# Graph attention over dense edge-count blocks: clip split between ScalarE and VectorE, denominators from added blocks

## The edit

ScalarE now makes two passes for each step: max(score/8 + 5, 0) from PSUM to SBUF, and, one step behind it, the exponential of that less 5, in place. The score banks are free after the first pass. VectorE makes one pass instead of two, min(., e^5) times the count. VectorE also adds masked blocks into two buffers, one step behind the mask, in six additions a group: blocks 0 and 2, 1 and 3, then 4 into the first; 5 and 7, 6 and 8, then 9 into the first. The denominator products read these two sums, twice a group instead of five times.

```diff
-                    pe.wait_ge(s_exp0, it - 1)
+                    pe.wait_ge(s_low, it - 1)
...
-            def denominators(it):
+            def denominators(g, half):
+
+                cn = CHUNKS[groups0[g][1]][1]
+                pe.wait_ge(s_acc, len(ADDS) * g + 3 + 3 * half)
+                if half == 0 and g >= 2:
                     pe.wait_ge(s_zb, g - 1)
                 for n in range(4):
-                    hh, odd = divmod(n, 2)
+                    hh, which = divmod(n, 2)
                     last = nc.tensor.matmul(ps[32 * n:32 * n + 32, 6 + g % 2, 0:cn], ones[0:B, 0:32],
-                                            probs[(it - 1 + odd) % RING][:, hh * cn:(hh + 1) * cn],
-                                            start=(i == 1), stop=(i == NB - 1))
+                                            added[which][:, hh * cn:(hh + 1) * cn], start=(half == 0), stop=(half == 1))
...
                 for n in (it + 1, it + 2):
                     if n < len(steps0):
                         scores(n)
+                if g >= 1 and i == 1:
+                    denominators(g - 1, 1)
                 weighted(it - 1)
                 weighted(it)
-                denominators(it)
+                if i == 5:
+                    denominators(g, 0)
...
+            def exps(it):
+                cn = CHUNKS[steps0[it][2]][1]
+                p = probs[it % RING][:, 0:2 * cn]
+                act.wait_ge(s_low, it + 1)
+                nc.scalar.activation(p, p, ACT.Exp, bias=negated_bound[0:B, :]).then_inc(s_exp0, 1)
+
             for it, (g, pr, c, i) in enumerate(steps0):
...
-                    act.wait_ge(s_den, (it - RING) // 2 + 1)
+                    act.wait_ge(s_acc, sums_reading(it - RING))
                 nc.scalar.activation(probs[it % RING][:, 0:2 * cn].rearrange("p (a b) -> p a b", a=2),
-                                     ps[0:B, 2 * (it % 2):2 * (it % 2) + 2, 0:cn], ACT.Exp, scale=SCALE).then_inc(s_exp0, 1)
+                                     ps[0:B, 2 * (it % 2):2 * (it % 2) + 2, 0:cn], ACT.Relu, bias=bound[0:B, :],
+                                     scale=SCALE).then_inc(s_low, 1)
+                if it >= 1:
+                    exps(it - 1)
...
+            def add_masked(it):
+
+                g, i = divmod(it, NB)
+                cn = CHUNKS[groups0[g][1]][1]
+                for n, (at, which, terms) in enumerate(ADDS):
+                    if at != i:
+                        continue
+                    left, right = ((it - i + j) % RING for j in (terms[0], terms[-1]))
+                    into = added[which][:, 0:2 * cn]
+                    dve.wait_ge(s_mask, it + 1)
+                    if g == 0 and n == 0:
+                        dve.wait_ge(s_cev, NB)
+                    if len(terms) == 1:
+                        dve.wait_ge(s_acc, len(ADDS) * g + n)
+                    elif which == 0 and (g or n):
+                        dve.wait_ge(s_den, 2 * g + (n > 2))
+                    nc.vector.tensor_tensor(into, into if len(terms) == 1 else probs[left][:, 0:2 * cn], probs[right][:, 0:2 * cn],
+                                            ALU.add).then_inc(s_acc, 1)
+
             for it, (g, pr, c, i) in enumerate(steps0):
...
                 dve.wait_ge(s_exp0, it + 1)
-                nc.vector.tensor_scalar(p, p, LO, HI, ALU.max, ALU.min).then_inc(s_clip, 1)
-                dve.wait_ge(s_clip, it + 1)
                 p = p.rearrange("p (a b) -> p a b", a=2)
                 many_heads = counts[:, i, c0:c0 + cn].rearrange("p (a b) -> p a b", a=1).to_broadcast([B, 2, cn])
-                nc.vector.tensor_tensor(p, p, many_heads, ALU.mult).then_inc(s_mask, 1)
+                nc.vector.scalar_tensor_tensor(out=p, in0=p, scalar=HI, in1=many_heads, op0=ALU.min,
+                                               op1=ALU.mult).then_inc(s_mask, 1)
+                if it >= 1:
+                    add_masked(it - 1)
```

More of the change, by code:

```diff
@@ L54 @@
 SCALE = DH ** -0.5
+CLIP = 5.0
 TABLE_ROWS = 128 * 12216
@@ L157, in graph_kernel @@
         bqs = view(s0 + 190, KT)
+        bound = view(s0 + 186, 1)
+        negated_bound = view(s0 + 187, 1)
         norm_steps = [sem(f"norm_{n}") for n in ("stats", "mean_var", "root", "inverse", "turned", "normed", "turned_stored")]
@@ L315, in ln0_gpsimd @@
             nc.gpsimd.memset(epst[:], EPS).then_inc(s_const, 1)
-            pool.wait_ge(s_const, 4)
+            nc.gpsimd.memset(bound, CLIP).then_inc(s_const, 1)
+            nc.gpsimd.memset(negated_bound, -CLIP).then_inc(s_const, 1)
+            pool.wait_ge(s_const, 6)
             nc.gpsimd.affine_select(out=ident[:], in_=ident[:], compare_op=ALU.not_equal, fill=1.0, base=0,
@@ L324, in ln0_gpsimd @@
                            allow_small_or_imprecise_dtypes=True).then_inc(s_const, 1)
-            pool.wait_ge(s_const, 8)
+            pool.wait_ge(s_const, 10)
         def ln0_vector(dve):
             nc.vector.memset(zeros, 0.0).then_inc(s_zero, 1)
-            dve.wait_ge(s_const, 8)
+            dve.wait_ge(s_const, 10)
             ln0_v(dve)
@@ L344, in ln0_tensor @@
         def ln0_tensor(pe):
-            pe.wait_ge(s_const, 8)
+            pe.wait_ge(s_const, 10)
             ln0_pe(pe)
@@ L349, in ln0_scalar @@
             load_x(act, h0, 1)
-            act.wait_ge(s_const, 8)
+            act.wait_ge(s_const, 10)
             ln0_s(act)
@@ L774, in graph_kernel @@
         assert Mem.probs + 2 * N + 4 * CHUNKS[0][1] + 16 + 512 <= Mem.pad
-        s_sc, s_exp0, s_clip, s_mask = (sem(n) for n in ("scores0", "exps0", "clipped0", "masked0"))
+        s_sc, s_low, s_exp0, s_mask = (sem(n) for n in ("scores0", "scores0_above_lower_bound", "exps0", "masked0"))
+        s_acc = sem("masked0_added")
         s_pv, s_den, s_zev, s_zc, s_zr, s_zw, s_zt, s_zb, s_norm = (sem(n) for n in (
@@ L780, in graph_kernel, with sums_reading @@
         s_bn0 = sem("bn0_mean_var")
-        LO, HI = 6.737946999085467e-03, 148.4131591025766
+        HI = 148.4131591025766
+        added = [view(a, 2 * CHUNKS[0][1], p=B) for a in (Mem.dinvB, Mem.turned)]
+        assert 2 * CHUNKS[0][1] <= N and Mem.turned + 2 * CHUNKS[0][1] <= Mem.zeros
+        ADDS = ((2, 0, (0, 2)), (3, 1, (1, 3)), (4, 0, (4,)), (7, 0, (5, 7)), (8, 1, (6, 8)), (9, 0, (9,)))
+        def sums_reading(it):
+            g, i = divmod(it, NB)
+            return len(ADDS) * g + [i in terms for _, _, terms in ADDS].index(True) + 1
         def pieces_of(cn):
@@ L833, in weighted @@
                 last.then_inc(s_pv, 1)
-            def denominators(it):
-                g, pr, c, i = steps0[it]
-                cn = CHUNKS[c][1]
-                if i == 1 and g >= 2:
+            def denominators(g, half):
+                cn = CHUNKS[groups0[g][1]][1]
+                pe.wait_ge(s_acc, len(ADDS) * g + 3 + 3 * half)
+                if half == 0 and g >= 2:
                     pe.wait_ge(s_zb, g - 1)
                 for n in range(4):
-                    hh, odd = divmod(n, 2)
+                    hh, which = divmod(n, 2)
                     last = nc.tensor.matmul(ps[32 * n:32 * n + 32, 6 + g % 2, 0:cn], ones[0:B, 0:32],
-                                            probs[(it - 1 + odd) % RING][:, hh * cn:(hh + 1) * cn],
-                                            start=(i == 1), stop=(i == NB - 1))
+                                            added[which][:, hh * cn:(hh + 1) * cn], start=(half == 0), stop=(half == 1))
                 last.then_inc(s_den, 1)
@@ L885, in attend0_tensor @@
                     spread(g - 1)
+            denominators(len(groups0) - 1, 1)
             columns(len(groups0) - 1)
@@ L891, in store_denominators @@
                 cn = CHUNKS[groups0[g][1]][1]
-                act.wait_ge(s_den, 5 * (g + 1))
+                act.wait_ge(s_den, 2 * (g + 1))
                 if g >= 2:
@@ L926, in attend0_scalar @@
                     store_spread(g - 1)
+            exps(len(steps0) - 1)
             store_denominators(len(groups0) - 1)
@@ L978, in attend0_vector @@
                     normalise(g - 1)
+            add_masked(len(steps0) - 1)
             normalise(len(groups0) - 2)
@@ L992, in bn0_sync @@
             sp.wait_ge(s_pv, len(steps0))
-            sp.wait_ge(s_den, len(steps0) // 2)
+            sp.wait_ge(s_den, 2 * len(groups0))
             for j, a in enumerate((wl1, wr1, wl2)):
```

## What the kernel has to compute

```python
score = jnp.einsum('ehd,ehd->eh', K[src], Q[dst]) * scale
score = jnp.exp(jnp.clip(score, -5.0, 5.0))[..., None]
msg = V[src] * score
wV = jax.ops.segment_sum(msg, dst, num_segments=N)
Z = jax.ops.segment_sum(score, dst, num_segments=N)
return (wV / (Z + 1e-06)).reshape(N, D)
```

## The kernel as it stood

| | |
|---|---|
| time, median of 3 runs | 1486.02 us (1485.26 to 1487.38) |
| profiled execution: time, span | 1483.96 us, 1482.2 us |
| mean granted TensorE clock | 0.979 |
| busy over the span: PE, DVE, ACT, POOL | 94%, 63%, 38%, 27% |
| first attention, exponentials (L917) to the last weighted products | 278 to 558 us |
| its score matmuls (L817), weighted (L831) | 102.7, 100.8 us busy |
| its ScalarE exponential of a step, from PSUM (L917) | 0.86 us, x120 |
| its VectorE clip (L965), x120 | 0.64 us on average |
| `normalise`: L952, L954, L956 | 0.59, 0.59, 0.60 us |
| `store_denominators`, `widen`, `store_spread` (L895, L902, L909) | 0.53, 0.63, 0.52 us |

### One profiled run, no edit

The page is one execution under the profiler, slowest core; times in us unless marked ns, Lnnn a source line. Parts: engine busy times, 40 slices in busy tenths (PEclk is TensorE's granted clock), DMA queues, the critical chain, the costliest instruction groups (busy, mean ns, idle before and its releaser), DMA issues.

```text
span 1482.2 us, 23945 instructions
## 1 busy us (share of the span) xinstructions
PE 1387.9 (94%) x9364; PEld 811.8 (55%) x9364; DVE 936.3 (63%) x1428; ACT 568.3 (38%) x1032; POOL 396.8 (27%) x204
## 2 busy tenths in 40 slices
PE   5999999999999995999999999978998999999998
PEld 3555999633323233555554444545455677777775
DVE  5964998687887878621221224254116899999995
ACT  5112898544344435001100120134004566566564
POOL 0000000445555553662464454455000000000000
PEclk9999999999999996999999999988999999999999
DMA  7569999211001113002201112216207766777740
GB/s 214 182 196 324 336 336 291 32 3 2 2 2 2 3 2 94 2 6 83 58 2 3 2 2 62 41 3 137 77 0 167 157 152 165 174 175 176 177 105 22
DMA packets 103929, 147.11 MB, mean 99 GB/s; under 512 B 72984, under 2 KB 73614, under 8 KB 101296
## 3 DMA queue, kind: packets, MB, share of 16 engines
q1 hardware_dynamic: 32911, 144.35, 35.6%
q0 software_dynamic: 70720, 1.06, 4.8%
q10 hardware_dynamic: 195, 0.27, 0.1%
HBM read 86.24 MB, written 59.05 MB: 98 GB/s over the span
## 4 chain that ended last, share of the span: by engine, by line
PE 84%; DVE 7%; DMA 3%; ACT 2%; issue 2%; SPq 1%; PEld 0%; PEldq 0%; ACTq 0%; DVEq 0%
PE ps L379 21%; PE ps L448 13%; PE ps L720 8%; PE ps L1481 6%; PE ps L1511 6%; PE ps L831 6%; PE ps L1496 5%; PE ps L817 5%; PE ps L1207 5%; PE ps L843 3%; DMA mem<-edge_masks 2%; PE ps L1535 2%; DVE mem L969 1%; DVE mem L184 1%; DMA mem<-in_wk 1%
## 5 line engine op out<-in xcount | busy, mean ns | idle before, releaser
L618 POOL DMA_INDIRECT edge_weights<-mem x170 | 371.5, 2185 | 630.6 <-DMA edge_weights<-mem 630.4
L379 PE MATMUL ps<-mem 128*128 128x417 f32 (+2 forms) x816 | 314.0, 545 | 5.1 <-DMA mem<-in_wk 3.1
L379 PEld LDWEIGHTS ps<-mem 128*128 128x128 f32 (+1 forms) x816 | 155.5, 192 | 155.0 <-issue 151.6
L448 PE MATMUL ps<-mem 125*128 125x417 bf16 (+1 forms) x1080 | 203.3, 350 | 4.5 <-issue 1.8
L1612 DVE SCALAR_TENSOR_TENSOR mem<-mem 125x1250 f32<-125x1250 f32 x80 | 194.8, 2444 | 11.5 <-ACT mem L1561 9.4
L448 PEld LDWEIGHTS ps<-mem 125*128 125x128 bf16 x1080 | 104.9, 97 | 103.0 <-issue 8.1
L1561 ACT ACTIVATE mem<-mem 125x1250 f32<-125x1250 f32 x80 | 107.5, 1344 | 126.2 <-DVE mem L1600 126.1
L917 ACT ACTIVATE mem<-ps 125x834 f32<-125x834 f32 (+1 forms) x120 | 98.4, 862 | 101.2 <-PE ps L817 101.2
L969 DVE TENSOR_TENSOR mem<-mem 125x834 f32<-125x834 f32 (+1 forms) x120 | 123.4, 1028 | 4.1
L720 PE MATMUL ps<-mem 125*125 125x125 bf16 x2100 | 123.8, 221 | 0.3 <-ACT mem L686 0.3
L720 PEld LDWEIGHTS ps<-mem 125*125 125x125 bf16 x2100 | 123.1, 138 | 1.6 <-ACT mem L686 0.6
(11 more groups left out here) (151 smaller groups left out, 1213.7 us busy)
## 6 DMA issues: line engine op xcount, KB each, us to landing
edge_weights<-mem SPq DMA_DIRECT2D x12, 4072.0 KB, 45.4
mem<-edge_weights SPq DMA_DIRECT2D x10, 4375.0 KB
mem<-edge_keys_row SPq DMA_DIRECT2D x10, 1062.5 KB, 6.1
mem<-edge_weights SPq DMA_DIRECT2D x10, 507.8 KB
mem<-in_x SPq DMA_DIRECT2D x10, 448.0 KB
edge_masks<-mem SPq DMA_DIRECT2D x10, 305.2 KB
mem<-edge_masks SPq DMA_DIRECT2D x10, 273.4 KB
edge_weights<-mem POOLq DMA_INDIRECT x170, 3.6
```

Source lines behind the costliest of these rows:

```text
L379: last = nc.tensor.matmul(bank(u)[:, 0:right.shape[-1]], left, right, start=(j == 0), stop=(j == len(pairs) - 1))
L448: last = nc.tensor.matmul(ps[:, u % 8, 0:cn], left, cpart(counts[:, i, c0:c0 + cn]), start=(n == 0 and i == 0), stop=(n == len(passes) - 1 ...
L618: pool.indirect_dma_start(table, bass.IndirectOffsetOnAxis(ap=widx[:, t:t + 1], axis=0), wsum[:, t, :], None, compute_op=ALU.add).then_inc ...
```

## Expected

TensorE was taken to bound the stage, 21.57 of 23 us a group; 23.75 + 1.2 + 1.1 + 2.1 + 3.4 = 31.6 us against 23, over eleven full groups and a lighter first, about 90 us lost: 1575 us, likely 1540 to 1612.

## Measured

The kernel now needs 7.9% more time.

The changed kernel takes 1604.25 us (median of 4 runs, 1602.57 to 1606.39) against 1486.57 us for the kernel before: ratio 1.0785, 95% interval 1.077 to 1.080, slower by 118 us. The profiled execution has a span of 1601.8 us, with a mean granted TensorE clock of 0.950 (0.979 before).

A forecast was written before the change was run, and what follows sets the result against it.

The forecast's parts named there:

- The loop of two steps: Scores, ramp, exponential, mask and weighted product in series, with hops about 4.75 us a turn, against 4.0 of TensorE work before.
- columns and spread: TensorE's columns and spread, forecast to add 1.2 us a group in series to the turns.
- the wait for the addition: First half of the denominators on TensorE, forecast to wait for the addition behind mask 5: 1.1 us a group more.
- The jobs inside the loop: Ramp 6 behind ScalarE's widening, about 2.1 us; ramp 9 behind the spread's storing, mask 9 behind addition and normalisation, about 3.4.
- the clock: TensorE clock falling in the new gaps; given no term, only covered by the upper part of the range 1540 to 1612 us.
- By busy time alone: Whole stage: about 20 us a group would do, with ScalarE at some 19 us a group.
- the strongest way to the other side: Waits overlap and busy time sets the pace: some 2.5 us a group gained, 1456 us; faster by over 0.2%: 0.05.

## Afterwards

### Why the direction and the size came out, and which term was missing

**The main cause** is one of order, not of work. The change issues the exponential of step n behind the ramp of step n+1 on ScalarE. The ramp needs the scores n+1, and TensorE issues those in the same turn as the weighted product n, which waits for exponential and mask n. So each turn of two steps is a chain through three engines, and no turn overlaps the next. With the exponential moved directly behind its own ramp, and all the changed work kept, the kernel took 1472.8 us instead of 1604.3, and was 0.9% faster than the kernel before (interval 0.6% to 1.1%). A group of ten steps took 23.2 us before, 33.7 us with the change, and 21.8 us with that order. On the page of the profile the loop shows in VectorE's wait for the exponentials, 192.4 us in all where its clips had waited 31.5, and in TensorE's wait for the masks, 109.0 us where it had been 12.9.

**The loop of two steps.** It was forecast at about 4.75 us a turn. The trace has 4.8 us from one pair of scores to the columns behind its weighted products. With only ScalarE's widening and its storing of the spread put one step later, a group took 26.2 us, where the forecast's loop, columns and spread and the wait for the addition add up to 23.75 + 1.2 + 1.1 = 26.05. One of these terms had the right size for another reason: the first half of the denominators was to wait 1.1 us for the addition behind mask 5, but it followed its weighted product at once (493.18 us, that product having started at 492.25 and taken 0.92). Its turn is 0.9 us longer than a plain one, 5.7 us against 4.8 in that run, because the denominator products themselves take 0.91 us. The loop with these terms is 3.0 us a group above the kernel before, and 39 us in the measured time (1525.6 against 1486.7).

**The jobs inside the loop.** The widening and the storing of the spread wait for other engines, and the ramp that the next products need stands behind them in ScalarE's order; the normalisation stands ahead of the mask of step 9 on VectorE. The forecast gave them 2.1 + 3.4 = 5.5 us a group. The clock was held up in one run by 32 small products a group that nothing reads, put into TensorE's waits; a group took 31.4 us there. Of this 0.7 us are a delay by these fillers, so about 30.7 us stand against the 31.6 forecast. With the two jobs one step later it was 26.2. The jobs so cost about 4.5 us a group: 1.4 for the widening, forecast at 2.1, and 3.1 for the storing with the normalisation, forecast at 3.4. Between the two measured times lie 61 us (1586.8 and 1525.6), of which some 12 are the fillers' delays, by estimate (0.7 a group, about 2 more in the first group, 3.3 in the last); about 49 are the jobs. The Trainium skill, "PSUM — Partial Sum Buffer", section "Engine vs sequencer instructions", states that the queues of ScalarE and VectorE are strictly first in, first out; the trace agrees, with ScalarE idle for 2.71 us in front of the widening, and the ramp behind it starting 2.4 us after its scores began, where 1.0 us is what it takes when nothing stands ahead of it.

**The step that was mis-sized is the clock.** The sum of the forecast left it out and only widened the range for it, so the forecast was 1575 us and the time 1604. Behind the long waits for the masks of steps 5 and 9 (2.8 and 2.9 us) the granted clock fell, for a stretch, to the lower of its two levels, 1.2 GHz: the same pair of scores took 1.67 us at full clock and 2.75 or 3.15 us there, and the denominators 1.47 instead of 0.91. The mean granted clock of a group was 0.85. With the filler products in the waits it was 1.00, and the kernel 17 us faster in spite of them. A group was 2.3 us shorter and, without the fillers' 0.7 us of delay, would be 3.0 us shorter by estimate: about 30 us for the kernel, which is what lies between 1575 and 1604 us. The Trainium skill, "TensorE: Matmul & The Clock Gate", section "What's actually happening", gives the same two levels and ties them to how busy the engine has been; the trace agrees, as its shortest and its longest score record, 507 and 1058 ns, are close to that ratio.

**The adding up.** 39 us of loop, about 49 us of jobs inside it and about 30 us of clock make the 118 us; the last two are divided by the estimate of the fillers' delays. The parts aren't independent: with the jobs moved, the clock stayed at 1.00 by itself, so that one move brought 79 us.

**Where luck helped.** Without the clock some 88 us are lost, and the forecast had about 90, but it is made up differently. Eleven groups at 31.6 us instead of 23 would be 95 us, which the forecast took down to 90. The groups between the first and the last lose about 7.5 us each, not 8.6. The first, which was to have little of the loss, loses 6.9 us (its denominators are stored at 313.7 us instead of 306.8), and the last about 7 (27.2 us instead of 20.1). Jobs priced too high and a first group priced too low cancel.

**What the change was thought to give and take in work.** By busy time alone a group was put at about 20 us. With the exponential behind its own ramp a group took 21.8 us, paced by ScalarE: its two passes take 1.86 us a step, 18.6 us a group, its three jobs 1.7, and it stood idle for about 1.4 us, ahead of the widening and of the spread's storing. The exponential from SBUF took 0.98 us, where 0.94 was forecast. So the strongest way to the other side, that the waits would overlap and the kernel gain, does not happen in this order, but does in another. VectorE's six additions were rightly taken as about even with the ten clips that go: it is busy for 925.0 us of the run, 936.3 before. Leaving the additions out and taking all five denominator products back left the time at 1604.1 us, with a clock that fell less. The ramp cost a little more than the one-pass exponential from PSUM, 0.952 against 0.863 us; the Trainium skill, "ScalarE: Activation LUTs", section "What ACT_TABLE_LOAD costs", gives about 93 ns for a bias read from memory, and the 89 ns here agree, though the function differs as well and no run parts the two.

**What stays open.** With the weighted products one step later on TensorE and ScalarE's order as changed, the kernel took 1529.4 us, where I had expected 1455 to 1485. That forecast put a group, with the waits for the widening and the normalisation left in, at 21 to 22.5 us, and it took 25.5 to 29.1. The widening still held a ramp that scores waited 1.83 us for, and the spread's storing waited 4.25 us. How the 43 us above the kernel before divide between these and the clock (mean 0.963) was not measured.

### What to carry to other kernels

Before splitting a pass in two and lagging the second half by a step, draw the ring: which product releases the buffer, which instruction stands ahead of it in each engine's order, and whether the ring closes within one turn. When each engine of a stage is idle a good part of the time and each waits for its neighbour, the profile points to a ring. One long wait is not enough: ScalarE waited 101.2 us for the scores in the kernel before as well. Compare each engine's wait with the same wait before, and follow one turn in the timeline. The cure is in the order: run the lagging half directly behind the first, or put jobs that wait for other engines where nothing that a neighbour needs stands behind them. A long wait of TensorE can also have a price in its clock, as the waits of 2.8 us had here and those of 1.4 us had not; the sum should carry it as a term of its own.

### What was not expected of the hardware

Useless TensorE work shortened the kernel: 32 more small products a group, 1604.3 to 1586.8 us, with the stage's clock from 0.85 to 1.00. Waits of 1.4 to 1.5 us in each turn left the clock at 1.00 (26.2 us a group with the jobs moved), while waits of 2.8 to 2.9 us in two turns of five went with a fall. And a product of 95 columns in f32 with a full 125 by 125 weight took 0.24 us (2.20 us for nine), so that fillers sized too freely cost 39 us (1643.4 us against 1604.3).
